# Layer 1 of an edge convolution: maxima that read PSUM, and one bias product for four tiles

## The chip, the cores and the metric

One NeuronCore of a Trainium2 chip runs the whole program. The metric is device time in microseconds from launch to end. Engines: TensorE (PE, with its weight loads PEld), VectorE (DVE), ScalarE (ACT), GpSimd (POOL) and SyncE (SP, which here only issues transfers). ScalarE and GpSimd also issue transfers from their own queues.

## The reference, cut to what matters

50,000 nodes with 128 values each and 25,000 edges sorted by destination. The input is normalised and clipped at zero; then two layers of the same form; the result is added to the input.

```python
def _leaky(x): return jnp.where(x >= 0, x, 0.01 * x)
def _edge_conv(x, src, dst, W1, b1, W2, b2):
    x_i, x_j = x[dst], x[src]
    h = jnp.concatenate([x_i, x_j - x_i], axis=-1)
    m = _leaky(h @ W1 + b1) @ W2 + b2
    return jax.ops.segment_sum(m, dst, num_segments=N_NODES)
h = _leaky(_layer_norm(_edge_conv(h, src, dst, W1_0, ...), ln_g0, ln_b0))   # layer 0
h = _leaky(_layer_norm(_edge_conv(h, src, dst, W1_1, ...), ln_g1, ln_b1))   # layer 1
return x + h
```

The leaky step is the larger of a value and 0.01 times it. In layer 1 it is taken twice: of edge rows inside the convolution, and of nodes at the end. The bias `b2` enters a node as often as it has edges, so a run of edges with one destination has to add a count times `b2`.

## The kernel before, in words

The edges are 196 tiles of 128, in 49 groups of four. One step of a layer's loop takes in one group; earlier groups stand at later stages, so a step carries work of up to ten groups. All engines run hand-written instruction streams in order; semaphores alone tie them together, and the order of the work is the order of the code in `pool_fast`, `scalar_fast`, `vector_fast`, `tensor_fast` and `sp_fast`.

A step s of layer 1:

- GpSimd (L576) gathers the four tiles of source rows of group s + 2 from the table in DRAM, one indirect DMA each. Then it adds the input rows to two finished windows of nodes (L590, from `t_ring` into `x_ring`). A gather takes a slot of `e_x` that the edge sum of three groups before has set free (`z_made`).
- TensorE: spreads the destination numbers over the partitions (L988), makes the destination part of the edge rows in bank `b_h` (L995, eight instructions, since an fp32 product takes two), places window 2u (L895, u = s - 8), makes the messages of group s - 3 (per tile one bias product of three bf16 rows, L1005, and one product with `w2c`, L1008), sums edges with the same destination for group s - 1 (a zero row L915 that opens the bank, then L903) and places window 2u + 1.
- VectorE: scales four message tiles to rows (L855, L859), takes the leaky step of two windows (L849: both operands are ScalarE's copy `e_v` in SBUF), adds the gathered rows to `b_h` into `z_rows` (L870; the page calls it `e_hidT`), takes the leaky step of the edge rows (L875: both operands `z_rows`), compares destinations (L743) and makes two one-hot tiles (`one_hot`, L728 and L731), which wait for the window loads.
- ScalarE: copies each placed window out of `b_p` (L611), issues the store of the rows, squares the messages (L703), copies the sums (L710), takes a root (L713), and issues loads and stores of node rows.
- SyncE: issues the four loads of each window (L526) once the rows of the group behind it are stored.

In layer 0 node windows are copied out by ScalarE and the counts enter the sums as three bf16 rows at once (`bias_rows[:, 0, :]`), so its product with the counts is one of 512 columns already.

Of the kernel before, what the change touches and what calls it, by code (L numbers as in the profile page):

```python
# [12 lines left out]
P = 128  # L13
# [4 lines left out]
K = 4  # L18
# [12 lines left out]
def build(nc, x, src, dst, weights, out):  # L31
# [26 lines left out]
    count_dram = nc.dram_tensor("counts", [SLOTS], BF16, kind="Internal").ap()  # L58
# [4 lines left out]
    with ExitStack() as ctx:  # L63
# [48 lines left out]
        LINE_OUT = 16 * 4  # L112
# [53 lines left out]
        CONSTS = 10  # L166
# [13 lines left out]
        row_hand = sem("row_hand")  # L180
# [34 lines left out]
        e_count = sb("e_count", [PARTS, RC, COLS], BF16)  # L215
# [52 lines left out]
        b_y = (psum[3], psum[4])  # L268

# [222 lines left out]
        def sp_fast(sp):  # L492
# [12 lines left out]
            def load_count(l, q):  # L505
# [7 lines left out]
                sp.dma_start(e_count[:, q % RC, :], count_dram[q * COLS:(q + 1) * COLS].partition_broadcast(PARTS)).then_inc(count_in[q % RC], 16)  # L513
# [86 lines left out]
        def scalar_fast(act):  # L600
# [87 lines left out]
            for s in range(STEPS[1] + 1):  # L688
                t, y, n, u = s - 2, s - 3, s - R1, s - R1 - 4
                for w in windows(s - R1 - 6):  # L690
                    act.wait_ge(nodes_raised, w + 1)
                    store_nodes(act, 1, w)
                for w in windows(u)[0:1]:
# [27 lines left out]
        def vector_fast(dve):  # L721
# [121 lines left out]
            def leaky_nodes(w):  # L843
# [4 lines left out]
                p_all = e_v[:, w % 2, :].rearrange("p (k d) -> p k d", k=K)  # L848
                nc.vector.scalar_tensor_tensor(t_ring[w % RT], p_all, SLOPE, p_all, ALU.mult, ALU.max).then_inc(nodes_made, 1)  # L849

            for s in range(STEPS[1]):
# [12 lines left out]
                if active(s):  # L864
                    dve.wait_ge(z_summed[1], s + 1)
                    dve.wait_ge(xj_in[s % RX], 64 * in_layer(1, s, RX, GROUPS))
                    need(dve, hid_made[1], s)
                    if s == 0:
                        dve.wait_ge(m_summed, GROUPS)
                    nc.vector.tensor_tensor(z_rows[:, :, :], b_h[:, :, :], e_x[:, s % RX, 1, :, :], ALU.add).then_inc(z_made, 1)  # L870
                    dve.wait_ge(z_made, s + 1)
                    need(dve, y_summed[1], s - RM + 1)
                    if s == 0:
                        dve.wait_ge(y_summed[0], GROUPS)
                    nc.vector.scalar_tensor_tensor(e_m[:, s % RM, :, :], z_rows[:, :, :], SLOPE, z_rows[:, :, :],  # L875
                                                   ALU.mult, ALU.max).then_inc(hid_made[1], 1)
                    same(1, s)
                for w in windows(o):
                    one_hot(1, w)

        def tensor_fast(pe):

            def place(l, w):
# [5 lines left out]
                else:  # L889
                    need(pe, nodes_sloped, w)  # L890
                    if w == 0:
                        pe.wait_ge(nodes_made, NODE_GROUPS)
                        pe.wait_ge(const_out, 32)
                for j in range(K):
                    last = nc.tensor.matmul(b_p[:, j, :], w_oh[0:W + 1, w % RH, j, :], w_win[0:W + 1, w % RW, j, 0:D], start=True,  # L895
# [3 lines left out]
            def sum_same(l, y, made):  # L899
# [9 lines left out]
                if l == 0:  # L909
# [3 lines left out]
                    nc.tensor.matmul(flat(b_y[y % 2]), bias_rows[:, 0, :], e_count[:, y % RC, :], start=True, stop=False)  # L913
# [65 lines left out]
            for s in range(STEPS[1]):  # L979
                y, t, u = s - 1, s - 3, s - R1 - 4  # L980
                if active(s):
# [8 lines left out]
                    need(pe, z_made, s)  # L990
# [8 lines left out]
                if active(t):  # L999
# [3 lines left out]
                    pe.wait_ge(count_in[t % RC], 16 * in_layer(1, t, RC, GROUPS))  # L1003
                    for k in range(K):
# [281 lines left out]
```

## Time and profile before

| | us |
|---|---|
| three runs | 1095.47, 1097.09, 1108.49 |
| median | 1097.09 |
| profiled execution, its own time | 1108.52 |
| its span | 1106.8 |
| mean granted TensorE clock | 0.876 |

Over the span TensorE is busy 86%, VectorE 75%, GpSimd 67% and ScalarE 54%. These are averages over two layers and a tail that have different limits, so the stage has to be looked at, and in it one step. Layer 1 runs from about 630 us to the end. In a view by stretches a clock of 1.00 is 2.4 GHz and 0.50 is 1.2 GHz. Two things are to be kept in mind: the end of a product is modelled, so TensorE can read as busy at any pace; and an instruction that has started but cannot go on, because something else holds what it needs, is booked as busy too.

### The profile page before, as it was taken

The page shows a single profiled execution, that of the slowest core. Times are in us where ns is not written, and L with a number is a line of the kernel's source. Part 1 is how long each engine was busy: PE and PEld are TensorE (multiplying, and loading weights), DVE is VectorE, ACT ScalarE, POOL GpSimd, SP SyncE. Part 2 cuts the span into 40 slices and gives each one's busy share as a digit, 9 for nine tenths or more (in the row PEclk, how much of TensorE's full clock was granted, in tenths as well). Part 3 has the DMA queues.
Part 4 walks back from the last instruction along what each step waited for, and adds up shares of the span by engine and source line. Part 5 has one row for each costly group of instructions (what it writes and reads, how often), then busy time and mean ns, then how long its engine had stood idle before and what let it go on. Part 6 is the DMA issues. An engine that isn't in the chain of part 4 may idle for free.

```text
span 1106.8 us, 22238 instructions
## 1 busy us (share of the span) xinstructions
PE 946.9 (86%) x5903; PEld 765.1 (69%) x5903; DVE 825.6 (75%) x2329; ACT 598.2 (54%) x1632; POOL 745.0 (67%) x705
## 2 busy tenths in 40 slices
PE   1567879898898998899875499999999999999974
PEld 1355667776777777777675377788877878878763
DVE  6765777887878887887662134599979988999873
ACT  0245878887888888888872111343334333433431
POOL 4877777777777777777200275488878888888344
PEclk9977999999999999999996555698879969998865
DMA  1222568877788787778655424499979988998886
GB/s 36 79 72 75 139 163 206 213 189 202 193 205 208 211 197 204 210 197 206 160 136 143 112 63 104 118 260 243 253 204 264 251 226 231 266 252 240 230 235 177
DMA packets 336531, 204.03 MB, mean 184 GB/s; under 512 B 30729, under 2 KB 320724, under 8 KB 336404
## 3 DMA queue, kind: packets, MB, share of 16 engines
q1 hardware_dynamic: 188532, 99.85, 36.4%
q10 hardware_dynamic: 129056, 64.16, 20.1%
q0 software_dynamic: 18816, 38.57, 13.5%
q8 instruction: 49, 0.80, 0.3%
q14 instruction: 78, 0.64, 0.2%
HBM read 124.92 MB, written 77.52 MB: 183 GB/s over the span
## 4 chain that ended last, share of the span: by engine, by line
PE 29%; POOL 27%; issue 21%; DVE 9%; ACT 6%; DMA 5%; SPq 3%; DVEq 0%; POOLq 0%; ACTq 0%
POOL e_x L576 14%; POOL e_x L569 13%; PE psum L903 7%; PE psum L895 7%; PE psum L1008 6%; PE psum L995 3%; DMA b_rows<-e_rows 2%; PE psum L1005 2%; SPq L526 2%; DMA e_x<-in_x,src_cols 2%; DVE e_rows L859 1%; DVE e_same L743 1%; ACT e_n L626 1%; DVE e_hidT L870 1%; PE psum L915 1%
## 5 line engine op out<-in xcount | busy, mean ns | idle before, releaser
L576 POOL DMA_INDIRECT e_x<-h_rows,src_cols x196 | 215.6, 1100 | 153.8 <-DMA h_rows<-w_out 92.5
L895 PE MATMUL psum<-w_win,w_oh 113*128 113x128 f32 x1568 | 246.0, 308 | 31.0 <-ACT w_out L606 19.7
L895 PEld LDWEIGHTS psum<-w_win,w_oh 113*128 113x128 f32 x1568 | 226.2, 222 | 37.3 <-issue 29.9
L576 POOL DMA_INDIRECT e_x<-in_x,src_cols x196 | 202.9, 1035 | 59.7 <-issue 58.2
L569 POOL DMA_INDIRECT e_x<-in_x,dst_idx x196 | 193.7, 988 | 73.4 <-issue 58.5
L903 PE MATMUL psum<-e_same,e_m 128*128 128x136 f32 (+2 forms) x1168 | 192.0, 314 | 0.0
L903 PEld LDWEIGHTS psum<-e_same,e_m 128*128 128x128 f32 x1168 | 169.0, 219 | 25.0 <-issue 24.1
L611 ACT ACTIVATE e_v<-psum 128x512 f32<-128x512 f32 x98 | 58.6, 598 | 184.9 <-PE psum L895 153.4
L731 DVE TENSOR_TENSOR w_oh<-node_iota,w_rel 112x512 f32<-112x512 f32 x196 | 141.9, 724 | 6.7
L792 DVE BATCH_NORM_STATS2 n_stats<-e_x 128x6 f32<-128x128 f32 x392 | 80.7, 279 | 69.2 <-DMA e_x<-in_x,src_cols 67.9
L703 ACT ACTIVATE e_yn<-psum 128x128 f32<-128x128 f32 x196 | 51.6, 278 | 114.7 <-PE psum L1008 113.0
L1008 PE MATMUL psum<-w2c,e_yT 128*128 128x128 f32 x392 | 107.2, 360 | 0.0
L875 DVE SCALAR_TENSOR_TENSOR e_m<-e_hidT 128x512 f32<-128x512 f32 x49 | 93.8, 1915 | 1.7
L626 ACT ACTIVATE e_n<-e_x,n_shift,n_inv 128x128 f32<-128x128 f32 x196 | 80.5, 490 | 0.7 <-DVE n_shift L826 0.5
L606 ACT ACTIVATE w_out<-psum 128x512 f32<-128x512 f32 x98 | 58.3, 595 | 35.7 <-PE psum L895 16.1
L657 ACT ACTIVATE e_yn<-psum,n_shift,n_inv 128x128 f32<-128x128 f32 x196 | 73.7, 462 | 6.4 <-DVE n_shift L826 5.6
L1008 PEld LDWEIGHTS psum<-w2c,e_yT 128*128 128x128 f32 x392 | 65.8, 211 | 14.9
L728 DVE TENSOR_SCALAR w_rel<-w_win,group_neg 112x4 f32<-112x4 f32 x196 | 50.2, 256 | 29.6 <-DMA w_win<-b_rows 29.5
L962 PEld LDWEIGHTS psum<-w,e_h1T 128*128 128x128 f32 x392 | 52.3, 196 | 24.9 <-issue 19.6
L995 PE MATMUL psum<-w1d,e_h1T 128*128 128x128 f32 x392 | 66.8, 322 | 0.0
L995 PEld LDWEIGHTS psum<-w1d,e_h1T 128*128 128x128 f32 x392 | 56.4, 222 | 15.1 <-issue 15.1
L949 PE MATMUL psum<-ident,e_n 128*128 128x128 f32 x196 | 32.0, 288 | 38.8 <-ACT e_hT L636 38.8
(163 smaller groups left out, 1684.0 us busy)
## 6 DMA issues: line engine op xcount, KB each, us to landing
w_win<-b_rows SPq DMA_DIRECT2D x784, 56.4 KB
h_rows<-w_out SPq DMA_DIRECT2D x98, 256.0 KB
e_line<-dst_lines SPq DMA_DIRECT2D x49, 288.0 KB
b_rows<-e_rows SPq DMA_DIRECT2D x49, 258.0 KB
b_rows<-e_rows ACTq DMA_DIRECT2D x49, 258.0 KB
e_x<-in_x ACTq DMA_DIRECT2D x49, 256.0 KB, 4.1
out<-e_x ACTq DMA_DIRECT2D x49, 256.0 KB, 4.9
w_out<-in_x ACTq DMA_DIRECT2D x36, 256.0 KB, 3.6
```

The lines of the kernel that those rows point to most:

```text
L569: pool.indirect_dma_start(e_x[:, slot, 0, k, :], None, table, bass.IndirectOffsetOnAxis(dst_idx[:, g * K + k:g * K + k + 1], 0)).then_inc( ...
L576: pool.indirect_dma_start(e_x[:, slot, 1, k, :], None, table, bass.IndirectOffsetOnAxis(src_cols[:, g * K + k:g * K + k + 1], 0)).then_inc ...
L611: nc.scalar.activation(e_v[:, w % 2, :], flat(b_p), ACT.Copy).then_inc(nodes_sloped, 1)
L626: last = nc.scalar.activation(e_n[:, 0, k, :], e_x[:, g1 % RX, 0, k, :], ACT.Identity, bias=n_shift[:, 4 + k:5 + k], scale=n_inv[:, 4 + k: ...
L657: last = nc.scalar.activation(e_yn[:, k, :], b_e[:, k, :], ACT.Identity, bias=n_shift[:, k:k + 1], scale=n_inv[:, k:k + 1])
L731: nc.vector.tensor_tensor(w_oh[0:W, w % RH, :, :], node_iota[0:W, :, :], w_rel[0:W, w % RW, :].unsqueeze(2).to_broadcast([W, K, P]), ALU.i ...
L792: of_x = nc.vector.bn_stats(n_stats[:, 4 + 4 * c + k, :], e_x[:, s % RX, c, k, :])
L875: nc.vector.scalar_tensor_tensor(e_m[:, s % RM, :, :], z_rows[:, :, :], SLOPE, z_rows[:, :, :], ALU.mult, ALU.max).then_inc(hid_made[1], 1)
L895: last = nc.tensor.matmul(b_p[:, j, :], w_oh[0:W + 1, w % RH, j, :], w_win[0:W + 1, w % RW, j, 0:D], start=True, stop=True)
L903: return nc.tensor.matmul(flat(b_y[bank % 2])[:, at:at + hi - lo], e_m[:, g % RM, k, :], e_same[:, g % RM, k, lo:hi], start=False, stop=stop)
L995: last = nc.tensor.matmul(b_h[:, k, :], e_h1T[:, s, k * P:k * P + P], w1d[1][:, :], start=True, stop=True)
L1008: last = nc.tensor.matmul(b_e[:, k, :], e_yT[:, k * P:k * P + P], w2c[:, :], start=False, stop=True)
```

## The change

It touches layer 1, and the setup as far as that needs it.

1. Edge leaky step. VectorE's sum writes back into `b_h` in place; ScalarE writes 0.01 times `b_h` to `z_rows`; VectorE then takes the larger of `b_h` and `z_rows`. On VectorE this maximum moves behind the comparison and the two one-hot tiles. TensorE may write `b_h` again only after the maximum (`hid_made`), no longer after the sum (`z_made`).
2. Node leaky step. ScalarE's copy of a placed window is scaled by 0.01, and VectorE takes the larger of the bank and the copy. Odd windows are placed in `b_f` and even ones in `b_p`; a placement waits for the maximum of the window two before, no longer for ScalarE's copy of the window before.
3. Bias. The counts lie in DRAM once for each of the three parts, so that four tiles load as twelve rows; `b2_block` holds the three rows of `b2` in four blocks, zero elsewhere. One product of twelve rows and 512 columns opens the bank for all four tiles; the four message products follow it.

```diff
-                nc.scalar.activation(e_v[:, w % 2, :], flat(b_p), ACT.Copy).then_inc(nodes_sloped, 1)
+                nc.scalar.activation(e_v[:, w % 2, :], flat(place_bank(1, w)), ACT.Copy, scale=SLOPE).then_inc(nodes_sloped, 1)
...
+                if active(s):
+                    act.wait_ge(z_made, s + 1)
+                    need(act, hid_made[1], s)
...
+                    nc.scalar.activation(z_rows[:, :, :], b_h[:, :, :], ACT.Copy, scale=SLOPE).then_inc(z_sloped, 1)
...
-                nc.vector.scalar_tensor_tensor(t_ring[w % RT], p_all, SLOPE, p_all, ALU.mult, ALU.max).then_inc(nodes_made, 1)
+                nc.vector.tensor_tensor(t_ring[w % RT], place_bank(1, w)[:, :, :], e_v[:, w % 2, :].rearrange("p (k d) -> p k d", k=K),
+                                        ALU.max).then_inc(nodes_made, 1)
...
-                    nc.vector.tensor_tensor(z_rows[:, :, :], b_h[:, :, :], e_x[:, s % RX, 1, :, :], ALU.add).then_inc(z_made, 1)
...
-                    nc.vector.scalar_tensor_tensor(e_m[:, s % RM, :, :], z_rows[:, :, :], SLOPE, z_rows[:, :, :],
-                                                   ALU.mult, ALU.max).then_inc(hid_made[1], 1)
-                    same(1, s)
-                for w in windows(o):
-                    one_hot(1, w)
+                    nc.vector.tensor_tensor(b_h[:, :, :], b_h[:, :, :], e_x[:, s % RX, 1, :, :], ALU.add).then_inc(z_made, 1)
+                    same(1, s)
+                for w in windows(o):
+                    one_hot(1, w)
+                if active(s):
+                    dve.wait_ge(z_sloped, GROUPS + s + 1)
...
+                    nc.vector.tensor_tensor(e_m[:, s % RM, :, :], b_h[:, :, :], z_rows[:, :, :], ALU.max).then_inc(hid_made[1], 1)
...
-                    need(pe, nodes_sloped, w)
+                    pe.wait_ge(nodes_made, NODE_GROUPS + max(w - 1, 0))
...
-                    need(pe, z_made, s)
+                    need(pe, hid_made[1], s)
...
-                    for k in range(K):
-                        nc.tensor.matmul(b_e[:, k, :], e_count[:, t % RC, k * P:k * P + P], bias_rows[:, 1, :], start=True, stop=False)
-                        if k == 0:
-                            pe.wait_ge(yT_copied[1], t + 1)
-                        last = nc.tensor.matmul(b_e[:, k, :], e_yT[:, k * P:k * P + P], w2c[:, :], start=False, stop=True)
+                    nc.tensor.matmul(flat(b_e), e_count[:, t % RC, 0:P], b2_block[:, :, :].rearrange("p k d -> p (k d)"), start=True, stop=False)
+                    pe.wait_ge(yT_copied[1], t + 1)
+                    for k in range(K):
+                        last = nc.tensor.matmul(b_e[:, k, :], e_yT[:, k * P:k * P + P], w2c[:, :], start=False, stop=(k == K - 1))
```

The setup writes the counts three times, clears `b2_block`, and SyncE fills it with four small loads in the fourth step of layer 0; layer 0's loads of counts take three rows of four pieces.

VectorE in a step of layer 1 with everything running, before (L870 the sum, L875 the edge leaky step, L743 the comparison, L728 and L731 the one-hot tiles, L855 and L859 the rows, L849 the nodes):

```order
L870 TENSOR_TENSOR e_hidT<-psum,e_x 128x512
L875 SCALAR_TENSOR_TENSOR e_m<-e_hidT 128x512
L743 TENSOR_TENSOR e_same<-psum,dst_cols 128x288 x2
L728 TENSOR_SCALAR w_rel<-w_win,group_neg 112x4
L731 TENSOR_TENSOR w_oh<-node_iota,w_rel 112x512
L728 TENSOR_SCALAR w_rel<-w_win,group_neg 112x4
L731 TENSOR_TENSOR w_oh<-node_iota,w_rel 112x512
L855 RECIPROCAL q_inv<-q_root 128x4
L859 SCALAR_TENSOR_TENSOR e_rows<-psum,q_inv,g_row 128x128 x4
L849 SCALAR_TENSOR_TENSOR e_n<-e_v 128x512 x2
```

and in the change, whose line numbers are others (L884 the sum, L893 the edge maximum, L865 the node maxima):

```order
L884 TENSOR_TENSOR psum<-psum,e_x 128x512
L760 TENSOR_TENSOR e_same<-psum,dst_cols 128x288 x2
L745 TENSOR_SCALAR w_rel<-w_win,group_neg 112x4
L748 TENSOR_TENSOR w_oh<-node_iota,w_rel 112x512
L745 TENSOR_SCALAR w_rel<-w_win,group_neg 112x4
L748 TENSOR_TENSOR w_oh<-node_iota,w_rel 112x512
L893 TENSOR_TENSOR e_m<-psum,e_hidT 128x512
L872 RECIPROCAL q_inv<-q_root 128x4
L876 SCALAR_TENSOR_TENSOR e_rows<-psum,q_inv,g_row 128x128 x4
L865 TENSOR_TENSOR e_n<-psum,e_v 128x512 x2
```

The edge step has moved from ahead of the comparison to behind the second one-hot tile, and both leaky steps have one operand in PSUM.

ScalarE in the change, one step (L473 stores of node rows, L709 the scaled copy of edge rows, L622 the scaled copies of windows, L494 the store of the rows, L720 squares, L727 the sums, L730 the root, L458 loads of node rows):

```order
L473 DMA out<-w_out 128x4x128
L473 DMA out<-e_zs 128x4x128
L709 ACTIVATE e_hidT<-psum 128x512
L622 ACTIVATE e_v<-psum 128x512
L494 DMA b_rows<-e_rows 128x4x129
L720 ACTIVATE e_yn,q_sum<-psum 128x128 x4
L727 ACTIVATE e_yT<-psum 128x512
L730 ACTIVATE q_root<-q_sum,eps_col 128x4
L629 ACTIVATE e_rows<-last_cols 128x4
L622 ACTIVATE e_v<-psum 128x512
L458 DMA w_out<-in_x 128x4x128 x2
```

L709 is the new row; it stands ahead of the first window's copy and of the store of the rows, and all the rest is as before.

## Rows read from the trace of the kernel before

**Rows 1.** Stretches: us, busy us (instructions) of the engines, clock, DMA share, GB/s.

```profile
300.00:400.00 100.00, 90.73 (x637) 74.71 (x636) 81.63 (x296) 88.13 (x199) 76.22 (x79) 1.00 0.81 205
...
646.36:708.91 62.55, 62.55 (x228) 46.23 (x227) 24.44 (x63) 12.23 (x67) 32.52 (x34) 0.50 0.37 92
708.91:1033.95 325.04, 323.47 (x1990) 261.84 (x1989) 302.41 (x579) 121.29 (x507) 268.48 (x226) 0.89 0.90 242
...
798.34:811.33 12.99, 12.99 (x52) 10.38 (x52) 9.04 (x20) 3.13 (x13) 9.82 (x9) 0.52 0.71 188
```

**Rows 2.** Timeline of GpSimd, one step: start, us, engine, line, operation, idle before.

```profile
840.14 1.24 POOL L576 DMA_INDIRECT e_x<-h_rows,src_cols  x1 [0.16 <-issue]
...
843.25 0.94 POOL L576 DMA_INDIRECT e_x<-h_rows,src_cols  x1 [0.30 <-issue]
844.50 1.17 POOL L576 DMA_INDIRECT e_x<-h_rows,src_cols  x1 [0.30 <-issue]
845.69 2.49 POOL L590 TENSOR_TENSOR e_x<-e_n,e_x 128x512 f32<-128x512 f32 x2
848.33 1.24 POOL L576 DMA_INDIRECT e_x<-h_rows,src_cols  x1 [0.16 <-issue]
```

**Rows 3.** Timeline of VectorE, the same step.

```profile
844.16 1.29 DVE L849 SCALAR_TENSOR_TENSOR e_n<-e_v 128x512 f32<-128x512 f32 x2
...
846.08 2.65 DVE L875 SCALAR_TENSOR_TENSOR e_m<-e_hidT 128x512 f32<-128x512 f32 x1
848.66 0.81 DVE L743 TENSOR_TENSOR e_same<-psum,dst_cols 128x288 f32<-128x288 f32 x2
...
854.28 2.65 DVE L875 SCALAR_TENSOR_TENSOR e_m<-e_hidT 128x512 f32<-128x512 f32 x1
```

**Rows 4.** Timeline of all engines in the start, where GpSimd has time.

```profile
689.41 0.69 DVE L875 SCALAR_TENSOR_TENSOR e_m<-e_hidT 128x512 f32<-128x512 f32 x1
...
689.65 1.27 POOL L576 DMA_INDIRECT e_x<-h_rows,src_cols  x1 [4.89 <-DVE e_hidT L870]
...
691.22 1.29 POOL L576 DMA_INDIRECT e_x<-h_rows,src_cols  x1 [0.30 <-issue]
```

**Rows 5.** VectorE's groups, 660 to 1060 us: count, busy us, mean ns, idle before.

```profile
L731 DVE TENSOR_TENSOR w_oh<-node_iota,w_rel 112x512 f32<-112x512 f32 x88 | 62.9, 715 | 3.0
...
L870 DVE TENSOR_TENSOR e_hidT<-psum,e_x 128x512 f32<-128x512 f32 x44 | 30.2, 686 | 13.3 <-PE psum L995 12.9
...
L728 DVE TENSOR_SCALAR w_rel<-w_win,group_neg 112x4 f32<-112x4 f32 x88 | 20.7, 235 | 0.0
```

**Rows 6.** Timeline of TensorE, one step at 2.4 GHz.

```profile
856.67 1.67 PE L903 MATMUL psum<-e_same,e_m 128*128 128x8 f32 x12
...
859.50 1.16 PE L995 MATMUL psum<-w1d,e_h1T 128*128 128x128 f32 x8
860.50 1.06 PE L895 MATMUL psum<-w_win,w_oh 113*128 113x128 f32 x8
861.49 0.22 PE L1005 MATMUL psum<-bias_rows,e_count 3*128 3x128 bf16 x1
...
863.79 0.39 PE L915 MATMUL psum<-zero_row 1*128 1x512 bf16 x1
864.11 1.67 PE L903 MATMUL psum<-e_same,e_m 128*128 128x8 f32 x12
```

**Rows 7.** Chain of waits in the start, at 1.2 GHz: start, us, what.

```profile
656.92 2.00 PE psum L995 x8
658.93 0.21 PE psum L1005
...
662.69 0.53 PE psum L915
```

**Rows 8.** Timeline of ScalarE: a copy of a window.

```profile
845.11 0.60 ACT L611 ACTIVATE e_v<-psum 128x512 f32<-128x512 f32 x1 [1.73 <-PE psum L895]
```

**Rows 9.** Waits in the tail, 1040 us to the end: total us, times, longest.

```profile
PE psum L895 <- ACT e_v L611: 11.3, 13, 1.7
```

More of the change, by code:

```diff
@@ L57, in build @@
     dst_dram = nc.dram_tensor("dst_lines", [EDGE_TILES, WIDE], F32, kind="Internal").ap()
-    count_dram = nc.dram_tensor("counts", [SLOTS], BF16, kind="Internal").ap()
+    count_dram = nc.dram_tensor("counts", [EDGE_TILES, PARTS, P], BF16, kind="Internal").ap()
     b_dram = nc.dram_tensor("b_rows", [SLOTS + P, D + 1], F32, kind="Internal").ap()
@@ L111, in build @@
         const_rows = sb("const_rows", [1, 2, D])
[L112 removed]
+        LINE_OUT = 16 * (3 + PARTS)
         line_counts = sb("line_counts", [LINES, 1])
@@ L165, in build @@
         MASKS = 9
-        CONSTS = 10
+        CONSTS = 11
         COLS_MADE = 2
@@ L268, in build, with place_bank @@
         b_y = (psum[3], psum[4])
+        def place_bank(l, w):
+            return b_f if l == 1 and w % 2 == 1 else b_p
         def flat(bank):
@@ L889, in place @@
                 else:
-                    need(pe, nodes_sloped, w)
+                    pe.wait_ge(nodes_made, NODE_GROUPS + max(w - 1, 0))
                     if w == 0:
-                        pe.wait_ge(nodes_made, NODE_GROUPS)
+                        pe.wait_ge(rows_made[0], GROUPS)
+                        pe.wait_ge(scaled, GROUPS)
                         pe.wait_ge(const_out, 32)
                 for j in range(K):
-                    last = nc.tensor.matmul(b_p[:, j, :], w_oh[0:W + 1, w % RH, j, :], w_win[0:W + 1, w % RW, j, 0:D], start=True,
+                    last = nc.tensor.matmul(place_bank(l, w)[:, j, :], w_oh[0:W + 1, w % RH, j, :], w_win[0:W + 1, w % RW, j, 0:D], start=True,
                                             stop=True)
@@ L912, in sum_same @@
                     pe.wait_ge(count_in[y % RC], 16 * uses(y, RC))
-                    nc.tensor.matmul(flat(b_y[y % 2]), bias_rows[:, 0, :], e_count[:, y % RC, :], start=True, stop=False)
+                    nc.tensor.matmul(flat(b_y[y % 2]), bias_rows[:, 0, :], e_count[0:PARTS, y % RC, :], start=True, stop=False)
                 else:
@@ L1051, in _ @@
             sp.wait_ge(counts_made, 1)
-            sp.dma_start(count_dram.rearrange("(p c) -> p c", c=ROW), run_counts[:, :]).then_inc(line_out, 16)
+            for c in range(PARTS):
+                sp.dma_start(count_dram[:, c, :].rearrange("(p a) c -> p a c", a=2),
+                             run_counts[:, :].rearrange("p (a c) -> p a c", a=2)).then_inc(line_out, 16)
             sp.wait_ge(line_out, LINE_OUT)
@@ L1134, in _ @@
             nc.vector.memset(blank[:, :], -1.0).then_inc(consts_set, 1)
+            nc.vector.memset(b2_block[:, :, :], 0.0).then_inc(consts_set, 1)
             nc.vector.memset(part_weights[:, :], 1.0).then_inc(consts_set, 1)
-            dve.wait_ge(consts_set, 9)
+            dve.wait_ge(consts_set, 10)
             nc.vector.memset(part_weights[0:1, :], 256.0).then_inc(consts_set, 1)
```

21 lines of the change are left out of this document (13 added, 8 removed).

## The prediction

> **What bounds the kernel now.** I read the stages first. Layer 1 falls into a start without placement, 39 steps with everything running, and a tail [rows 1]. The start holds TensorE at 1.2 GHz (granted clock 0.50) with TensorE busy all the time: TensorE bounds it. The 39 steps take 325.04 us, 8.33 each, at a mean clock of 0.89, and no engine looks idle: TensorE 323, VectorE 302, GpSimd 268 us. So each engine has to be followed through one step.
>
> GpSimd: from gather to gather a step is 848.33 - 840.14 = 8.19 us [rows 2]. It holds four gathers, two node sums (2.49) and short gaps before each gather, and waits for nobody. One gather lasts 0.94; the one before it in the row lasts 1.24, the one behind it 1.17.
>
> VectorE: its step is 854.28 - 846.08 = 8.20 us, and 2.58 of that is the edge leaky step L875 (846.08 to 848.66) [rows 3]. The same operation lasts 0.69 where GpSimd is quiet [rows 4]. At 846.08 GpSimd has just begun its two node sums, which end at 848.18, and L875 ends 0.55 us later. So VectorE stands still behind GpSimd, and the page books that as busy.
>
> TensorE: at 2.4 GHz a step is 864.11 - 856.67 = 7.44 us [rows 6], shorter than the other two. So GpSimd sets the step, VectorE is tied to it through L875, and TensorE runs on their heels, except where its clock is halved: one such step took 12.99 us at 0.52 [rows 1].
>
> **The change, part by part.** *Edge and node leaky steps.* L875 and L849 read SBUF twice; their successors read PSUM and SBUF. The nearest row is the edge sum L870, PSUM and SBUF to SBUF, 0.686 us [rows 5]. I take that for both maxima and for the new sum that writes PSUM in place (no row shows a VectorE write of this size to PSUM; 0.69 is the lower end, and 0.3 more would still be hidden). VectorE's step becomes 8.20 - 2.58 + 0.69 = 6.3 us: no longer a bound.
>
> The other half of the effect is on GpSimd. A gather beside L875 lasts 1.27 and one beside the one-hot L731 lasts 1.29 [rows 4], against 0.94 alone [rows 2]. In the step of rows 2 the gathers of 848.33 and 844.50 run beside L875 and the node step L849 [rows 3]; each should return to 0.94, 0.30 and 0.23 less. A gather beside the two one-hot products keeps its 1.29, since these are not touched. GpSimd's step: 8.19 - 0.53 = 7.66, say 7.7. Ends: 8.19 if no gather gets shorter, 7.3 if that one is freed too (0.35 more). I take 7.7 because the one-hot pair is as long as before and has to run somewhere in a step whose larger part is gathers.
>
> The Trainium skill's page "SBUF — State Buffer", section "Who interferes with whom", says that a VectorE instruction with two SBUF inputs contends with GpSimd instructions that read SBUF, and that writing DMA descriptors needs the other, the write side (given there as inferred). By that last part the gathers would gain nothing and the sum would end at 1090. The rows of gathers beside L875 and L731 speak against it, so it is a rival and not the forecast.
>
> *ScalarE* gets one scaled copy more per step, 0.60 us [rows 8]. With 121 us busy in 325 [rows 1] it has room.
>
> *TensorE.* Four bias products between four message products take 863.79 - 861.49 = 2.30 us at 2.4 GHz [rows 6]. After: one bf16 product of 512 columns, as the zero row (864.11 - 863.79 = 0.32), and eight fp32 instructions in a row behind a bf16 product, as L995 (860.50 - 859.50 = 1.00). That is 1.32, so 1.0 less: a step of 6.4. At 1.2 GHz: 662.69 - 658.93 = 3.76 before, 0.53 + 2.00 after [rows 7], 1.2 less.
>
> *New waits.* (a) L995 of the next step waits for the edge maximum, which now stands behind the comparison and both one-hot products. That loop is L995 1.00 [rows 6], sum 0.69, comparison 0.81 [rows 3], two one-hot steps of 0.235 + 0.715 each [rows 5], maximum 0.69: 5.1 us and a few wake-ups, under 7.7. Queued behind it on TensorE are all later products of the step, which lose nothing while the loop is shorter. (b) A placement waits for the node maximum of two windows before instead of the copy of the last one. On VectorE that maximum (0.64, half of the 1.29 of L849) comes after the reciprocal and the row products, the rest of VectorE's step: 8.20 from the start of one L875 to the next, less 2.58, 0.81, 1.90 for the one-hot steps, 1.29 and 0.69, leaves 0.9 [rows 3, 5]. So it ends some 1.6 us behind the edge maximum, while L995 lasts 1.0. TensorE may stand 0.6 us per step: 6.4 + 0.6 = 7.0, still under 7.7. (c) ScalarE's copy waits for the edge sum, and the store of the rows queues behind it: up to 1.29 + 0.69 + 0.60 = 2.6 us later than the row products allow. In 88 one-hot steps none waited for its window [rows 5], so this is covered as long as the slack there is over 2.6 us; how large it is, no row says.
>
> *Before layer 1*: two more writes of the counts, four small loads, one memset, smaller pieces in the loads of counts. They run beside waits of the setup; I put 0.5 us (0 to 2).
>
> **Sum, against the profiled 1108.52 us** (span 1106.8).
> - 39 steps: 39 x (8.33 - 7.7) = -24.6 (ends -5.5 and -40).
> - Six steps at 1.2 GHz from 646.36 to 708.91 [rows 1]: 6 x 1.2 = -7.2.
> - Tail: four more message groups, two at each clock, -4.4; the 13 waits of placements for ScalarE's copy, 11.3 us [rows 9], mostly lie beside window loads that SyncE issues one after another, so I count 1.6 of them. -6 (0 to -15).
> - Setup +0.5.
>
> 1108.5 - 37.3 = **1071 us**. The profiled run is 11.4 us above the median 1097.09. It holds stretches such as the 12.99 us step [rows 1], which the forecast replaces by steps at GpSimd's pace, so I forecast 1071 for the median too: 2.4% faster. About 2%, 22 us, is what a measurement of this kernel can tell.
>
> **Rivals.**
> 1. *GpSimd's step does not shorten* (25%). For it: GpSimd has work all step long, and the one-hot products or late window loads may hit more gathers than now. Then the steps stay at 8.19: -5.5 - 7.2 - 6 + 0.5, 1090 us, within 2%.
> 2. *More than forecast* (9%). All gathers at 0.94, step 7.3: 40 us from the steps, 1056; or the clock rises in the start already, where four gathers take 4 x 1.25 = 5.0 us (0.94 and a gap of 0.30 [rows 2]) against 8.7 on TensorE (9.91 less 1.2; the start's six steps are five of 9.91 and one of 13.0): up to 22 us more, 1034 to 1049. Against: in 62.55 us of the start it never rose, with TensorE busy throughout [rows 1].
> 3. *The rows come too late* (8%). The edge maximum stands behind the one-hot products, and these behind the window loads, which wait for rows that ScalarE now stores later. If this chain paces the step at 8.5 us, the 39 steps cost +6.6: 1102 us.
> 4. *The clock falls and stays* (5%), the case that ends slower. TensorE's step is 6.4 at a pace of 7.7, so it stands over a microsecond in each step, at the placement behind L995. A step at 1.2 GHz would be 12.99 - 1.2 = 11.8, 4.1 over the forecast. From 9 of the 39 steps the whole gain is gone, from 12 it is 2% slower than the median (1119), with all 39 it is 1231. For it: the halved step at 798.34. Against: in layer 0 TensorE is idle 9% of the time at a clock of 1.00 [rows 1].
>
> The Trainium skill's page "TensorE: Matmul & The Clock Gate", section "A second HAM failure mode: psum-queue depth-cycling", tells of a kernel whose TensorE idled briefly between groups and whose clock fell again and again; by that, rival 4 is the outcome, and layer 0's row here speaks the other way.
>
> That the change does not do what it says is excluded: the instruction order shows every replacement.
>
> **Chances.** Forecast 53%, rivals 25, 9, 8 and 5. Of the forecast's share I put 6 above 1075 (steps of 7.8 to 7.9). Faster by over 2%: 47 + 9 = 56%. Within 2%: 6 + 25 + 6 = 37%. Slower: 5 + 2 = 7%. The range 1048 to 1098 holds the forecast, rival 1, a third of rival 2 and some of rival 3, a little over 8 in 10.
>
> **What the profile after would show.** VectorE's two maxima at 0.69 each and its busy share in the steps down from 93% to about 80%; gathers of 0.94 beside them, steps of 7.7 from gather to gather; the message products eight in a row in about 1.0 us; fewer falls of the clock after the first placement; TensorE waiting at placements for VectorE. Wrong would be: gathers still at 1.2 (rival 1), one-hot steps waiting for window loads (3), a mean clock under 0.85 in the steps (4).

## The result, and the profile after

The changed kernel takes 1062.16 us (median of six runs, 1057.12 to 1072.87) against 1097.66 for the one before: a ratio of 0.965, 95% interval 0.960 to 0.970. The forecast was 1071. The profiled execution took 1072.87 us, span 1071.1, and is the longest of its six, as the profiled one before was one of the longer; so the two profiles differ by 35.7 us, as the medians do (35.5). Kernels that hold the new bias product go one of several ways from run to run, so some of their times below lie far apart, and a profile shows one of these ways.

I cut layer 1 at three events, the first, the tenth and the last edge leaky step on VectorE (633.37, 711.17 and 1037.29 us before, 633.71, 704.39 and 1009.12 after):

| stretch | before | after | change | forecast |
|---|---|---|---|---|
| to the first edge step | 633.37 | 633.71 | +0.3 | +0.5 |
| nine steps of the start | 77.80 | 70.68 | -7.1 | -7.2 |
| 39 steps | 326.12 | 304.73 | -21.4 | -24.6 |
| tail | 69.5 | 62.0 | -7.5 | -6 |

The view by stretches, first of the kernel before for the new cut (us, busy us of PE, PEld, DVE, ACT and POOL, clock, DMA share, GB/s), then of the changed one:

```profile
711.17:1037.29 326.12, 324.55 (x1997) 262.60 (x1995) 304.29 (x586) 121.89 (x508) 268.58 (x226) 0.89 0.90 243
```

```profile
646.22:702.93 56.71, 56.71 (x217) 44.96 (x216) 26.26 (x69) 16.87 (x75) 33.56 (x36) 0.50 0.45 114
704.39:1009.12 304.73, 267.89 (x1886) 218.18 (x1885) 298.78 (x586) 141.48 (x555) 253.40 (x224) 1.00 0.96 260
```

The start is still at 1.2 GHz (0.50), as in [rows 1]. The 39 steps hold the full clock, 1.00 instead of 0.89. VectorE is still booked 298.78 of 304.73 us, 98%, where I had forecast about 80%. The timelines of one step say why. GpSimd:

```profile
842.42 2.50 POOL L601 TENSOR_TENSOR w_out<-e_n,w_out 128x512 f32<-128x512 f32 x2
845.07 1.44 POOL L587 DMA_INDIRECT e_x<-h_rows,src_cols  x1 [0.16 <-issue]
846.82 0.94 POOL L587 DMA_INDIRECT e_x<-h_rows,src_cols  x1 [0.30 <-issue]
...
849.32 0.94 POOL L587 DMA_INDIRECT e_x<-h_rows,src_cols  x1 [0.31 <-issue]
850.28 1.28 POOL L601 TENSOR_TENSOR w_out<-e_hT,w_out 128x512 f32<-128x512 f32 x1
...
852.94 1.45 POOL L587 DMA_INDIRECT e_x<-h_rows,src_cols  x1 [0.16 <-issue]
```

From gather to gather 852.94 - 845.07 = 7.87 us, no wait between: GpSimd paces, as before (8.19, [rows 2]). Of the step's four gathers three last 0.94 and one 1.44. Before, in the same order, they lasted 1.24, 1.27, 0.94 and 1.17 (the one of 1.27, at 841.68, is not among [rows 2]): two got shorter, and the first got longer. VectorE in the same step:

```profile
841.65 0.69 DVE L884 TENSOR_TENSOR psum<-psum,e_x 128x512 f32<-128x512 f32 x1
842.25 0.81 DVE L760 TENSOR_TENSOR e_same<-psum,dst_cols 128x288 f32<-128x288 f32 x2
842.98 1.98 DVE L745 TENSOR_SCALAR w_rel<-w_win,group_neg 112x4 f32<-112x4 f32 x1
844.99 0.69 DVE L748 TENSOR_TENSOR w_oh<-node_iota,w_rel 112x512 f32<-112x512 f32 x1
845.60 0.22 DVE L745 TENSOR_SCALAR w_rel<-w_win,group_neg 112x4 f32<-112x4 f32 x1
845.85 0.69 DVE L748 TENSOR_TENSOR w_oh<-node_iota,w_rel 112x512 f32<-112x512 f32 x1
846.46 0.68 DVE L893 TENSOR_TENSOR e_m<-psum,e_hidT 128x512 f32<-128x512 f32 x1
...
848.31 1.28 DVE L865 TENSOR_TENSOR e_hT<-psum,e_v 128x512 f32<-128x512 f32 x2
```

The edge maximum and the sum cost what was forecast (0.68 and 0.69), the two node maxima 1.28 together. But the stall of L875 [rows 3] has not gone: it has passed on to L745, a subtraction of four columns, 0.22 alone and 1.98 here. It ends at 844.96, when GpSimd's sums have ended (842.42 + 2.50 = 844.92); the one-hot product behind it, L748 at 844.99, is then running when the gather of 845.07 begins, and that gather is the one of 1.44. TensorE:

```profile
847.20 1.16 PE L1010 MATMUL psum<-w1d,e_h1T 128*128 128x128 f32 x8 [0.23 <-DVE e_m L893]
849.13 1.13 PE L910 MATMUL psum<-w_win,w_oh 113*128 113x128 f32 x8 [0.77 <-DVE e_hT L865]
850.19 0.39 PE L1021 MATMUL psum<-b_block,e_count 12*128 12x512 bf16 x1
...
851.60 0.39 PE L930 MATMUL psum<-zero_row 1*128 1x512 bf16 x1
```

Bias and messages take 851.60 - 850.19 = 1.41 us instead of 2.30 [rows 6]. TensorE waits 0.23 and 0.77 for VectorE in each step; both are hidden behind GpSimd.

### The profile page after: what moved, and what is told of

Same layout as the page of the kernel before. It is cut to its first block, busy times and chain, and to the rows that moved or that the text cites. A ratio compares the mean times of both kernels' runs of the same rounds, so it can differ in the third digit from the quotient of the medians.

```text
span 1071.1 us, 22050 instructions
## 1 busy us (share of the span) xinstructions
PE 865.0 (81%) x5756; PEld 701.0 (65%) x5756; DVE 814.9 (76%) x2330; ACT 622.3 (58%) x1681; POOL 726.9 (68%) x705
## 4 chain that ended last, share of the span: by engine, by line
POOL 33%; DVE 22%; issue 20%; PE 8%; DMA 8%; SPq 5%; ACT 2%; DVEq 0%; POOLq 0%; ACTq 0%
POOL e_x L587 16%; POOL e_x L580 16%; DVE w_rel L745 7%; DVE e_rows L876 3%; SPq L535 3%; DMA e_x<-in_x,src_cols 2%; DMA b_rows<-e_rows 2%; DVE e_same L760 2%; DVE e_m L893 2%; DVE psum L884 2%; PE psum L910 2%; PE psum L918 2%; DVE e_hT L865 1%; PE psum L1024 1%; PE psum L1010 1%
## 5 line engine op out<-in xcount | busy, mean ns | idle before, releaser
L587 POOL DMA_INDIRECT e_x<-h_rows,src_cols x196 | 203.4, 1038 | 145.7 <-DMA h_rows<-w_out 91.1
L910 PE MATMUL psum<-w_win,w_oh 113*128 113x128 f32 x1568 | 226.9, 292 | 67.9 <-DVE e_n L865 24.7
L910 PEld LDWEIGHTS psum<-w_win,w_oh 113*128 113x128 f32 x1568 | 205.2, 204 | 78.4 <-issue 62.7
L918 PE MATMUL psum<-e_same,e_m 128*128 128x136 f32 (+2 forms) x1168 | 173.9, 295 | 0.0
L918 PEld LDWEIGHTS psum<-e_same,e_m 128*128 128x128 f32 x1168 | 153.4, 202 | 24.2 <-issue 23.6
L748 DVE TENSOR_TENSOR w_oh<-node_iota,w_rel 112x512 f32<-112x512 f32 x196 | 139.9, 714 | 6.7
L745 DVE TENSOR_SCALAR w_rel<-w_win,group_neg 112x4 f32<-112x4 f32 x196 | 113.8, 581 | 36.7 <-DMA w_win<-b_rows 36.7
L809 DVE BATCH_NORM_STATS2 n_stats<-e_x 128x6 f32<-128x128 f32 x392 | 80.5, 278 | 72.1 <-DMA e_x<-in_x,src_cols 70.7
L709 ACT ACTIVATE e_hidT<-psum 128x512 f32<-128x512 f32 x49 | 29.3, 597 | 162.5 <-DVE psum L884 162.5
L622 ACT ACTIVATE e_v<-psum 128x512 f32<-128x512 f32 x98 | 58.2, 595 | 70.8 <-PE psum L910 65.5
L1010 PEld LDWEIGHTS psum<-w1d,e_h1T 128*128 128x128 f32 x392 | 53.9, 213 | 25.4 <-DVE e_m L893 21.4
L720 ACT ACTIVATE e_yn<-psum 128x128 f32<-128x128 f32 x196 | 51.4, 277 | 26.8 <-PE psum L1024 26.8
L950 PE MATMUL psum<-w,e_hidT 128*128 128x128 f32 x392 | 54.9, 285 | 12.1 <-DVE e_hidT L857 12.1
L884 DVE TENSOR_TENSOR psum<-psum,e_x 128x512 f32<-128x512 f32 x49 | 33.8, 691 | 40.2 <-DMA e_x<-h_rows,src_cols 24.5
L1024 PE MATMUL psum<-w2c,e_yT 128*128 128x128 f32 x392 | 63.2, 310 | 0.0
```

The costliest lines, as they stand in the source:

```text
L587: pool.indirect_dma_start(e_x[:, slot, 1, k, :], None, table, bass.IndirectOffsetOnAxis(src_cols[:, g * K + k:g * K + k + 1], 0)).then_inc ...
L745: nc.vector.tensor_scalar(w_rel[0:W, w % RW, :], w_win[0:W, w % RW, :, D], group_neg[0:W, w:w + 1], None, ALU.add).then_inc(rel_made[l], 1)
L748: nc.vector.tensor_tensor(w_oh[0:W, w % RH, :, :], node_iota[0:W, :, :], w_rel[0:W, w % RW, :].unsqueeze(2).to_broadcast([W, K, P]), ALU.i ...
L809: of_x = nc.vector.bn_stats(n_stats[:, 4 + 4 * c + k, :], e_x[:, s % RX, c, k, :])
L910: last = nc.tensor.matmul(place_bank(l, w)[:, j, :], w_oh[0:W + 1, w % RH, j, :], w_win[0:W + 1, w % RW, j, 0:D], start=True, stop=True)
L918: return nc.tensor.matmul(flat(b_y[bank % 2])[:, at:at + hi - lo], e_m[:, g % RM, k, :], e_same[:, g % RM, k, lo:hi], start=False, stop=stop)
```

## The experiments

### Each part alone, and two without the third

Edits: the three numbered parts of the change, each applied to the kernel before by itself; then the change with four bias products as before.

> Part 1 alone (edge leaky step from PSUM, maximum behind the one-hot tiles); node step and bias products as before. Theory A (GpSimd's step sets the pace, and a gather is longer by 0.2 to 0.3 us for each VectorE instruction with two SBUF inputs that runs beside it): the gather beside the edge step returns to 0.94, those beside the node step and the one-hot tiles do not; step from gather to gather 8.0 to 8.1 instead of 8.19, and VectorE's stall behind the node sums passes on to the next instruction with SBUF inputs only, the 112x4 subtraction of the one-hot (about 2 us instead of 0.22). TensorE's product groups are as before, so the falls of its clock stay. Median about 1092 (1086 to 1098). Rival B (the steps got shorter because TensorE's step did): steps stay at 8.19, median 1097. Rival C (VectorE's own step paces): VectorE loses its 2.58 us step, steps fall to TensorE's 7.44, median under 1075.

> Part 2 alone (node leaky step from PSUM, two banks for placements); edge step and bias products as before. Theory A: the gather beside the node step loses its 0.23, so GpSimd alone would do 7.96 a step; but a placement now waits for the node maximum of VectorE, which still stands 2.6 us at the edge step, so TensorE's 7.44 plus up to 0.8 of waiting can hold the step near 8.0 to 8.2. Tail shorter by up to 7 us, since the 11.3 us of waits for ScalarE's copy go. Median 1080 to 1092. Rival B (TensorE's step decides): no change in the steps, tail gain only, 1090. Rival C (VectorE paces): VectorE's step is the same length, so 1090 to 1097.

> Part 3 alone (one bias product of twelve rows); both leaky steps as before. Theory A: the start gains 6 x 1.2 = 7 us; undisturbed steps stay at 8.19, since GpSimd's gathers collide as before; the three falls of the clock that cost about 4 us each in the 39 steps may go, since TensorE's step is 1.0 us shorter. Median 1082 to 1091. Rival B (TensorE's shorter step is the whole gain): steps 7.86, median about 1068.

> Parts 1 and 2 without part 3 (four bias products as before). Theory A: gathers are as in the changed kernel (one of 1.44, three of 0.94), so GpSimd could do 7.86 a step, but TensorE needs 7.44 plus the 1.0 us that it now waits in each step for VectorE's maxima, some 8.2 to 8.4: TensorE paces, clock falls stay. Start as before. Median 1085 to 1098. Rival (waits shrink when TensorE is late, since VectorE is then ready first): steps of 7.86, median 1077. Rival B: 1097.

| kernel | median us (runs) | before beside it | ratio, 95% | 39 steps, mean | start, nine steps |
|---|---|---|---|---|---|
| part 1 | 1086.67 (10) | 1096.35 | 0.990 to 0.997 | 7.98 | 76.8 |
| part 2 | 1089.65 (10) | 1096.35 | 0.991 to 0.999 | 7.98 | 76.9 |
| parts 1 and 2 | 1086.89 (10) | 1096.35 | 0.991 to 0.998 | 7.98 | 76.8 |
| part 3 | 1058.77 (4: 1045.0 to 1079.4) | 1096.35 | none | 7.78 | 48.6 |

Step means and start are from the one profile of each, between the same events as above (before: 8.36 and 77.8). The profile of before is one of its longer runs and those of the parts are not, so the steps differ by more than the medians. Part 3 alone brings as much as the whole change, and the two maxima, on which two thirds of my sum rested, bring 5 to 7 us by the ratios (0.993 to 0.995), together no more than either. In part 1 the stall passes on to the subtraction, as expected for it:

```profile
844.39 2.12 DVE L734 TENSOR_SCALAR w_rel<-w_win,group_neg 112x4 f32<-112x4 f32 x1
```

By my sum parts 1 and 2 should have given about -25 in the steps. Why they don't, the view by stretches of parts 1 and 2 and its TensorE show (line numbers are each kernel's own):

```profile
740.00:960.00 220.00, 220.00 (x1401) 178.88 (x1402) 184.20 (x416) 99.22 (x390) 184.86 (x166) 0.92 0.96 258
```

```profile
849.25 1.16 PE L1003 MATMUL psum<-w1d,e_h1T 128*128 128x128 f32 x8
...
856.68 1.16 PE L1003 MATMUL psum<-w1d,e_h1T 128*128 128x128 f32 x8
```

TensorE is busy 220 of 220 us and waits for nobody (the 1.0 us of waiting that theory A added to its step did not come); its step is 7.43 at 2.4 GHz and, with the drops of the clock (0.92), 7.98 on average, more than GpSimd's 7.86 in the changed kernel. With GpSimd eased, TensorE paces. Of theory A's numbers for part 3 alone (8.19 in the undisturbed steps, 1082 to 1091) none held. One step of its profile, GpSimd and then VectorE:

```profile
842.80 2.50 POOL L597 TENSOR_TENSOR e_x<-e_n,e_x 128x512 f32<-128x512 f32 x2
845.46 1.24 POOL L583 DMA_INDIRECT e_x<-h_rows,src_cols  x1 [0.16 <-issue]
...
848.26 0.94 POOL L583 DMA_INDIRECT e_x<-h_rows,src_cols  x1 [0.30 <-issue]
849.51 0.94 POOL L583 DMA_INDIRECT e_x<-h_rows,src_cols  x1 [0.30 <-issue]
```

```profile
843.77 2.69 DVE L856 SCALAR_TENSOR_TENSOR e_hT<-e_v 128x512 f32<-128x512 f32 x2
...
847.10 0.69 DVE L882 SCALAR_TENSOR_TENSOR e_m<-e_hidT 128x512 f32<-128x512 f32 x1
...
848.69 0.69 DVE L738 TENSOR_TENSOR w_oh<-node_iota,w_rel 112x512 f32<-112x512 f32 x1
...
849.56 0.69 DVE L738 TENSOR_TENSOR w_oh<-node_iota,w_rel 112x512 f32<-112x512 f32 x1
```

Here the untouched node steps (L856) stand behind the sums and the untouched edge step (L882) takes 0.69: VectorE meets the sums at another instruction. That the shorter TensorE, which feeds it, moved it there is likely but not shown; the same kernel does otherwise below. The step is 7.66. And this corrects my reading of the gathers. The one of 848.26 runs beside a one-hot product and lasts 0.94; so does the one of 849.51. What they have in common is that the product begins after the gather. The one of 845.46 finds L856 running and lasts 1.24. I laid the 1548 gathers from 740 to 960 us in the fourteen profiles of this case beside the VectorE instructions with two inputs in SBUF. All 446 that lasted over 1.0 us (1.03 to 1.48) began while such an instruction was running with 0.21 us or more left, and each is longer than 0.94 by what was then left less 0.1 us, to 0.03 us (0.35 left: 1.16; 0.40: 1.24; 0.45: 1.27; 0.60: 1.44). The other 1102 lasted 0.98 at most, and none found more than 0.1 us left; in 244 of them such an instruction began after the gather did. A running subtraction or reciprocal, with one such input, lengthened none of 63. This gives the four gathers of the step before too: L875, L731 and L849 ran at the starts of the first, second and fourth.

The Trainium skill's page "SBUF — State Buffer", section "Who interferes with whom", says that VectorE's instructions with two SBUF inputs contend with GpSimd's reads, that a `tensor_scalar` can enter a two-port mode and contend too, and that whoever is first blocks the other; the stalls of L875, L856 and L745 agree. That a two-input instruction leaves descriptor writing alone, which the page infers, agrees with the gathers of 0.94 above and not with those of 1.16 to 1.44. A gather also reads `src_cols` in SBUF; whether that read at its start or the writing of descriptors is held up, no run here tells.

### The change and part 3 again, on one chip

> The changed kernel itself once more, unaltered, to stand beside part 3 alone on one chip. Theory A, as amended by the four runs on its parts (the whole gain comes from the bias product; the two maxima then cost 0.2 us a step, since the subtraction of the one-hot and not the node step stands still behind GpSimd's sums): median 1062 again (1056 to 1073), start at 1.2 GHz, steps of 7.86. Rival (all three parts are needed for the gain): 1062, and part 3 alone clearly slower.

> Part 3 alone once more, since its four runs lay between 1045 and 1079. Theory A: two courses; in the shorter one the clock rises in the start of layer 1 (its steps there 4 to 6.6 us instead of 8.7) and later steps last 7.66, about 1046; in the longer one start and steps lie nearer to those of the changed kernel or of the kernel before, 1070 to 1080. Median below 1062 if the shorter course is the more frequent. Rival: the fast profile was an exception and the median lies above 1070.

The change: 1065.54 (5 runs, 1058.65 to 1074.57), ratio 0.964 to 0.976. Part 3 alone: 1067.10 (4 runs, 1050.47 to 1078.88), 0.951 to 0.969. No difference between them can be told, and part 3 alone lies between the 1062 and the 1070 named for it. Its profile this time shows the other way, GpSimd and VectorE:

```profile
841.31 1.14 POOL L583 DMA_INDIRECT e_x<-h_rows,src_cols  x1 [0.30 <-issue]
...
846.37 1.44 POOL L583 DMA_INDIRECT e_x<-h_rows,src_cols  x1 [0.16 <-issue]
```

```profile
840.95 1.28 DVE L856 SCALAR_TENSOR_TENSOR e_n<-e_v 128x512 f32<-128x512 f32 x2
...
844.21 2.03 DVE L735 TENSOR_SCALAR w_rel<-w_win,group_neg 112x4 f32<-112x4 f32 x1
846.28 0.69 DVE L738 TENSOR_TENSOR w_oh<-node_iota,w_rel 112x512 f32<-112x512 f32 x1
```

Steps of 8.05: the subtraction stands behind the sums, as in the changed kernel, and the node step is running when a gather begins (1.14). In this position part 2 would be worth just that 0.2: 8.05 - 0.2 = 7.85, the changed kernel's step. The falls of the clock do not end with part 3: from 740 to 960 us it is granted 0.92 here.

### The subtraction on ScalarE

```diff
+                for w in windows(s + 1 - R1 - 3):
+                    act.wait_ge(win_in[w % RW], 64 * in_layer(1, w, RW, NODE_GROUPS))
...
+                    nc.scalar.activation(w_rel[0:W, w % RW, :], w_win[0:W, w % RW, :, D], ACT.Identity,
+                                         bias=group_neg[0:W, w:w + 1]).then_inc(rel_made[1], 1)
...
-                nc.vector.tensor_scalar(w_rel[0:W, w % RW, :], w_win[0:W, w % RW, :, D], group_neg[0:W, w:w + 1], None,
-                                        ALU.add).then_inc(rel_made[l], 1)
+                if l == 0:
+                    nc.vector.tensor_scalar(w_rel[0:W, w % RW, :], w_win[0:W, w % RW, :, D], group_neg[0:W, w:w + 1], None,
+                                            ALU.add).then_inc(rel_made[l], 1)
```

> The changed kernel with the 112x4 subtraction of the one-hot tiles moved from VectorE to ScalarE. Rule read from the traces so far: a gather is longer only where a VectorE instruction whose inputs are all in SBUF is already running when the gather begins, and by about what is left of it less 0.1 us. By that rule the one-hot product itself now stands still behind the node sums, ends 0.40 us after the next gather begins (as L875 did), and that gather lasts 1.24 instead of 1.44: step 7.66, 39 x 0.2 = 8 us less, median about 1054. Rival 1 (the short subtraction is what hurts the gather): all four gathers 0.94, step 7.36, median 1043. Rival 2 (the number of one-hot products beside it sets the length): gather stays at 1.44, step 7.86, median 1062.

1125.41 us, ratio 1.017 to 1.029: slower, and none of the three foresaw it. The waits of 740 to 960 us:

```profile
ACT w_rel L740 <- DMA w_win<-b_rows: 57.2, 32, 4.0
ACT e_hidT L709 <- issue: 39.6, 20, 2.8
```

ScalarE now waits for the window loads, and queued behind that wait stand the store of the rows, which those loads need, and the copies for which VectorE and TensorE wait. The rule itself held: a pair of one-hot products that was stalled until the sums ended gave the next gather 1.24 (at 853.07).

### The subtraction's result in PSUM

```diff
+            if l == 1:
+                return flat(psum[1])[0:W, 3 * P + K * (w % RW):3 * P + K * (w % RW) + K]
+            return w_rel[0:W, w % RW, :]
...
-                nc.vector.tensor_scalar(w_rel[0:W, w % RW, :], w_win[0:W, w % RW, :, D], group_neg[0:W, w:w + 1], None,
+                rel = rel_place(l, w)
+                nc.vector.tensor_scalar(rel, w_win[0:W, w % RW, :, D], group_neg[0:W, w:w + 1], None,
...
                     need(pe, same_made[1], s)
+                    need(pe, oh_made[1], 2 * (s - R1 - 3))
```

> The changed kernel with the result of the 112x4 subtraction written to free columns of a PSUM bank, so that the one-hot product reads PSUM and SBUF and no VectorE instruction of a step reads SBUF alone except the subtraction's input; TensorE spreads the next destination numbers only after the one-hot tiles. By the rule: no gather over 0.94, no stall of VectorE, GpSimd's step 4 x 0.94 + 3 x 0.30 + 0.16 + 2.50 + 0.04 = 7.36; 39 x 0.5 = 19.5 us less than the changed kernel, median about 1043 (with TensorE's step of about 6.9 and VectorE's of 6.1 below it). Rival 1 (the transfers, busy 0.97 of the time in the steps, set the pace): steps of 7.6 or more, TensorE or VectorE waiting for window loads, median 1052 to 1062. Rival 2 (the loop over the maxima paces): step stays at 7.86.

GpSimd's second sum and the gather behind it, and VectorE meanwhile:

```profile
849.55 1.28 POOL L607 TENSOR_TENSOR e_zs<-e_hT,e_zs 128x512 f32<-128x512 f32 x1
850.99 0.96 POOL L593 DMA_INDIRECT e_x<-h_rows,src_cols  x1 [0.16 <-issue]
```

```profile
849.25 0.21 DVE L752 TENSOR_SCALAR psum<-w_win,group_neg 112x4 f32<-112x4 f32 x1
849.49 0.69 DVE L755 TENSOR_TENSOR w_oh<-node_iota,psum 112x512 f32<-112x512 f32 x1
```

The rule holds: no stall beside the sums (0.21 instead of 1.98), no gather over 0.98. The time does not: 1072.50 (4 runs, 1038.34 to 1077.05), no interval. One run of the four, 1038.34, lies near the 1043 expected; the profile is of the longest. In it steps go from 6.1 to 11.9, mean 8.03, for VectorE now waits for window loads:

```profile
DVE psum L752 <- DMA w_win<-b_rows: 31.2, 14, 5.5
```

### A fifth of the transfers left out

Edit in both kernels, the changed one and the one just told: the loads of node rows bring one of a window's four tiles, so the outputs of the other three are not the reference's.

```diff
-                eng.dma_start(to[:, :, :], x[first:first + COLS, :].rearrange("(j p) d -> p j d", p=P)).then_inc(signal, 16)
+                eng.dma_start(to[:, 0, :], x[first:first + P, :]).then_inc(signal, 16)
```

> The changed kernel with the loads of node rows from the input cut to one of four tiles of a window (the other three keep what lay there; 384 of some 2060 KB of transfers in a step are left out). Theory A (GpSimd's gathers and sums set the step of the changed kernel): step stays at 7.86, since no instruction of GpSimd gets shorter, median 1055 to 1062, the little coming from the tail. Rival (the transfers, busy 0.97 of the time, already set it): step falls towards 7.86 x 0.81 = 6.4, held by TensorE at 6.5, median about 1010.

> The same cut of the loads of node rows, made in the kernel whose one-hot product reads PSUM (gathers 0.94, no stall; its steps went between 6.5 and 11 us with waits for window loads). Theory A (there the transfers are the bound): with a fifth of them gone the window loads come in time, most steps near 6.5 to 7.4, and the time falls by 39 x 0.8 = 30 us or more against that kernel, to about 1030 or below. Rival (the chain from the store of the rows to the load of the windows is too long in itself, whatever the traffic): waits for window loads stay, mean step 7.8, median about 1070.

The changed kernel: 1057.53 us, its steps 7.86 to the hundredth as before. The other: 1031.06, ratio 0.933 to 0.950, GpSimd's steps in the stretch below 7.38, close to the 7.36 worked out for GpSimd without a longer gather. The stretch of 740 to 960 us, the changed kernel's and then the other's:

```profile
740.00:960.00 220.00, 191.62 (x1345) 155.77 (x1344) 217.09 (x421) 100.64 (x393) 189.59 (x168) 1.00 0.80 212
```

```profile
740.00:960.00 220.00, 201.54 (x1430) 165.81 (x1430) 181.10 (x445) 102.92 (x419) 187.49 (x179) 1.00 0.86 226
```

The share of the transfers falls from 0.97 to 0.80 and the changed kernel's step does not move: the transfers do not set it. In the other kernel VectorE waits 0.5 us for windows in this stretch instead of 31.2: without longer gathers the loads were what came late.

### Parts 2 and 3; the edge maximum ahead of the one-hot tiles

```diff
-                for w in windows(o):
-                    one_hot(1, w)
                 if active(s):
                     dve.wait_ge(z_sloped, GROUPS + s + 1)
...
                     nc.vector.tensor_tensor(e_m[:, s % RM, :, :], b_h[:, :, :], z_rows[:, :, :], ALU.max).then_inc(hid_made[1], 1)
+                for w in windows(o):
+                    one_hot(1, w)
```

> Parts 2 and 3 without part 1 (edge leaky step from SBUF as before, ahead of the comparison). Theory A (the edge step needs no change once the bias product is one): by the rule on gathers the step is 7.66 where the edge step stands behind the sums and 7.86 where the subtraction of the one-hot does; median 1050 to 1066, not slower than the changed kernel. Rival (part 1 is needed so that the edge step does not meet the sums again): steps of 7.98 as with part 2 alone, median 1070 to 1080.

> The changed kernel with the edge maximum put back ahead of the one-hot tiles. Theory A (GpSimd sets the step, and which VectorE instruction runs when a gather begins sets GpSimd's): the subtraction of the one-hot still stands behind the sums and the first one-hot product still runs when the gather begins (1.44), step 7.86; only the three steps of the start in which the maximum stood behind the one-hot tiles get shorter, by 1.7 us each at most: median 1057 to 1062. Rival (the wait of TensorE for the edge maximum paces): step 7.6, median 1050.

Parts 2 and 3: 1063.87 us (1056.93 to 1076.76), ratio 0.958 to 0.976, not to be told from the change, though its steps are 7.98, as the rival had it: the edge step stands behind the sums. The maximum ahead: **1045.85 us** (4 runs, 1035.75 to 1055.08), ratio 0.940 to 0.966 to the kernel before. All four lie below every run of the changed kernel (1057.12 and up in eleven; the kernel before beside them has medians of 1096.96 to 1099.64), so this version beats both. I had expected 7.86 a step; it is 7.38 from gather to gather. GpSimd, VectorE and ScalarE:

```profile
850.55 2.50 POOL L601 TENSOR_TENSOR w_out<-e_n,w_out 128x512 f32<-128x512 f32 x2
853.21 0.96 POOL L587 DMA_INDIRECT e_x<-h_rows,src_cols  x1 [0.16 <-issue]
...
860.59 0.96 POOL L587 DMA_INDIRECT e_x<-h_rows,src_cols  x1 [0.16 <-issue]
```

```profile
854.24 0.69 DVE L891 TENSOR_TENSOR e_m<-psum,e_hidT 128x512 f32<-128x512 f32 x1 [1.21 <-ACT e_hidT L709]
854.85 0.22 DVE L745 TENSOR_SCALAR w_rel<-w_win,group_neg 112x4 f32<-112x4 f32 x1
855.10 0.69 DVE L748 TENSOR_TENSOR w_oh<-node_iota,w_rel 112x512 f32<-112x512 f32 x1
```

```profile
853.61 0.60 ACT L709 ACTIVATE e_hidT<-psum 128x512 f32<-128x512 f32 x1 [3.76 <-POOL w_out L601]
```

VectorE waits 1.21 us at the maximum for ScalarE's scaled copy, which stands behind the node stores and so behind GpSimd's sums. When it goes on, the sums are over (853.05) and the gather of 853.21 has begun, so no instruction with two SBUF inputs has more than 0.10 us left at the start of a gather: all last 0.94 to 0.98. A wait that costs nothing has taken the place of the stall, and it keeps VectorE out of GpSimd's way. The transfers go through at 278 GB/s with no wait for windows from 740 to 960 us, so their amount alone is not what made the loads late in the kernel with PSUM. What did (VectorE running ahead, or the added order of TensorE) stays open.

Its start differs too. TensorE, in the changed kernel and then here:

```profile
643.98 0.40 PE L1003 MATMUL psum<-e_line,part_weights 2*128 2x288 bf16 x2 [1.41 <-DVE e_same L760]
...
645.68 0.60 PE L1021 MATMUL psum<-b_block,e_count 12*128 12x512 bf16 x1
```

```profile
649.93 0.60 PE L1021 MATMUL psum<-b_block,e_count 12*128 12x512 bf16 x1
650.47 1.77 PE L1024 MATMUL psum<-w2c,e_yT 128*128 128x128 f32 x8
652.17 0.39 PE L930 MATMUL psum<-zero_row 1*128 1x512 bf16 x1
```

In the one the clock falls to 1.2 GHz at 645.7, two groups behind a wait of 1.41 us, and stays down for 57 us although TensorE never waits again there; in the other it rises at 652, after ten microseconds of work at 1.2 GHz without a wait. Nine steps of the start take 70.7 and 48.8 us. Of the ten profiles with the single bias product, five show such a rise between 649 and 688 us, of the four without it none (their next rises come from 691 on). What decides it within one kernel was not settled; part 3 alone did both (48.6 and 63.6).

## Why the prediction was right or wrong, point by point

The time came within 1% and each line of the table within 3.2 us, but part of the reasoning was wrong, and the sum was right in good part by luck: errors offset each other, and the two maxima, which carry two thirds of it, add nothing that can be told to the bias product, which I had credited with 7.2 us in the start and 4.4 in the tail.

- *Who paces* (right): GpSimd, at 7.86. The transfers cut by a fifth changed nothing, and where all gathers lasted 0.94 to 0.98 the step fell to 7.38, in two kernels.
- *Two gathers return to 0.94* (the number near, the reason wrong): 0.33 saved a step instead of 0.53. The gather beside the one-hot tiles, which I had left at its length, came down from 1.27, that beside the node step from 1.17, and that beside L875, which was to lose 0.30, rose from 1.24 to 1.44. I priced a gather by what runs beside it; what counts is what runs when it begins.
- *"VectorE's step becomes 6.3 us: no longer a bound"* (the step that failed): its work is 7.86 - 1.76 = 6.1, but it stands another 1.76 behind the sums at L745. I removed the stalled instruction and took the stall to go with it; the next one with only SBUF operands took it over, though the order showed it right there. The loop that I put at 5.1 us holds that 1.76 too, and TensorE waits 0.23 at the edge product, where I had none, and 0.77 at the placement instead of 0.6.
- *The bias product, 1.0 and 1.2 us less* (right: 2.30 - 1.41 = 0.9 at 2.4 GHz, 8.69 a step of the start instead of 9.91), but mis-credited: I counted it as nothing in the steps, since GpSimd paces there. Alone it brings as much as the whole change. With it VectorE met GpSimd at other instructions, and TensorE's step, 7.4 before, is 0.9 shorter and no longer follows close on GpSimd's. The clock falls 13 times in the 39 steps before and never in the changed kernel's profile (0.89 and 1.00), but twice and ten times in the two profiles of part 3 alone, so its share in the gain is not shown. Nor is why the clock falls: before, TensorE was busy 324.55 of 326.12 us.
- *The 39 steps*: -21.4 for -24.6, by two errors that offset each other. 39 x (8.20 - 7.86) = 13.3 is GpSimd's shorter step, for which my sum had 39 x (8.19 - 7.7) = 19.1. The other 8.1 are steps off the pace, mostly those disturbed by falls of the clock before (326.12 - 39 x 8.20 = 6.3) and shorter last ones after (39 x 7.86 - 304.73 = 1.8); my sum had 39 x (8.33 - 8.19) = 5.5 for the former.
- *Rivals.* The gathers did get shorter, so rival 1 fell. The rise of the clock in the start, the second half of rival 2, is real, but in other kernels than this one's profiles. Rivals 3 and 4 did not come: 0.5 us of waiting for windows in 304.73, clock 1.00 although TensorE waits 1.0 in each step. There the page "TensorE: Matmul & The Clock Gate" of the Trainium skill, section "A second HAM failure mode: psum-queue depth-cycling", does not describe these rows.
- *Tail*: -7.5 for -6, not taken apart by a run of its own. By the same cut it is 61.8 us in the profile of part 1, 68.1 in that of part 2 and 61.9 in that of part 3, with different courses of the clock; so the placements' waits, which part 2 takes away, seem worth little, and the rest stays open.

## What to carry to other kernels

When two engines lock each other out, a stall belongs to the place in time and not to the instruction that shows it: take that instruction away, and look up in the order which one with the same operands stands there next. With two engines of nearly equal pace (here GpSimd 8.2, TensorE 7.4 and its clock), run each part of a change by itself before crediting it: easing GpSimd's gathers gave under 1%, and the part that seemed off the path gave as much as all three. Where a stalled instruction comes back, an order that puts a harmless wait ahead of it can be worth more than a cheaper instruction (7.86 to 7.38 a step by moving one loop).

## What the runs showed of the hardware

- In these profiles an indirect gather (0.94 us) was held up only by a VectorE instruction with two SBUF inputs that already ran when the gather began (446 of 1548, 1.03 to 1.48 us); one that began 0.05 us later cost it nothing.
- A `tensor_scalar` on four columns of SBUF stood 1.98 us behind GpSimd's additions; with its result in PSUM it took 0.21 beside them.
